# Twenty products of zeros before the first real product of thread 0, in a graph stack on eight cores

**Trace summary.** One profiled execution on the slowest core, in us unless ns is written; L12 is line 12 of the kernel. 1 busy time (PEld: TensorE's weight loads), 2 busy tenths in 40 slices (PEclk: granted clock), 3 DMA queues, 4 the chain that ended last, 5 costly groups with the idle time before them and its releaser, 6 DMA issues. The chain is left out here.

```text
span 262.0 us, 6051 instructions; the slowest of 8 cores (259.9 to 262.0 us)
## 1 busy us (share of the span) xinstructions
PE 239.1 (91%) x2196; PEld 160.8 (61%) x2196; DVE 206.2 (79%) x584; ACT 173.9 (66%) x462; POOL 49.9 (19%) x70
## 2 busy tenths in 40 slices
PE   6599999999999999999999999998999999999700
PEld 6488646446465544645566876986576687788500
DVE  0469786948555567785999999999799899997994
ACT  2347376767753566346489999994469999998310
POOL 1004714030120213123152000002027000001342
PEclk9689999999999999999999999999999999999985
DMA  5898000040212004000333300000142310000004
GB/s 116 255 324 303 29 1 0 20 64 20 60 23 60 0 14 69 0 1 3 125 117 120 124 4 3 3 1 4 63 160 78 126 61 4 3 3 4 0 0 160
DMA packets 18381, 16.51 MB, mean 63 GB/s; under 512 B 9904, under 2 KB 16176, under 8 KB 18224
## 3 DMA queue, kind: packets, MB, share of 16 engines
q1 hardware_dynamic: 18352, 16.14, 21.1%
HBM read 6.69 MB, written 1.05 MB: 30 GB/s over the span
## 5 line engine op out<-in xcount | busy, mean ns | idle before, releaser
L670 ACT ACTIVATE p_sb<-sp,s_min 128x256 f32<-128x256 f32 x128 | 63.4, 500 | 1.4 <-DVE s_min L918 1.3
L918 DVE CUSTOM_DVE_ANT_0 sp<-bank,neg_mask 128x256 f32<-128x256 f32 x128 | 47.4, 418 | 3.5 <-issue 2.5
L527 PE MATMUL bank<-ident,p_sb 128*128 128x128 f32 x256 | 34.8, 275 | 0.4 <-DVE pt L944 0.2
L527 PEld LDWEIGHTS bank<-ident,p_sb 128*128 128x128 f32 x256 | 28.8, 140 | 3.1 <-issue 1.2
L944 DVE COPY pt<-bank 128x512 f32<-128x512 f32 x40 | 26.5, 683 | 1.6 <-PE bank L527 1.3
L999 POOL TENSOR_TENSOR keep<-tz,hF 128x512 f32<-128x512 f32 x12 | 15.5, 1315 | 63.1 <-ACT tz L615 63.1
L266 PE MATMUL bank<-af_hi,W_hi 128*128 128x512 f16 x72 | 27.3, 379 | 0.0
L267 PE MATMUL bank<-af_hi,W_lo 128*128 128x512 f16 x72 | 27.3, 379 | 0.0
L670 ACT ACTIVATION_READ_ACCUMULATOR p_sb<-sp,s_min 128x1 f32 x128 | 24.6, 192 | 0.0
L497 PE MATMUL bank<-ks,qs 96*128 96x256 f16 x128 | 23.6, 274 | 1.0 <-DVE s_min L918 0.6
L259 PE MATMUL bank<-W_hi,xn_hi 128*128 128x256 f16 x64 | 18.6, 291 | 4.0 <-DVE W_lo L1139 4.0
(11 more groups left out here) (150 smaller groups left out, 555.7 us busy)
## 6 DMA issues: line engine op xcount, KB each, us to landing
raw_b<-in_weights SPq DMA_DIRECT2D x1, 2304.0 KB, 17.5
qs<-q_hi SPq DMA_DIRECT2D x16, 128.0 KB, 2.3
ks<-k_hi SPq DMA_DIRECT2D x16, 128.0 KB, 2.3
raw_a<-in_weights SPq DMA_DIRECT2D x3, 512.0 KB, 9.3
rows<-in_x SPq DMA_DIRECT2D x4, 256.0 KB, 7.9
raw_a<-in_weights SPq DMA_DIRECT2D x4, 256.0 KB, 7.6
qs<-q_lo SPq DMA_DIRECT2D x8, 128.0 KB, 2.4
ks<-k_lo SPq DMA_DIRECT2D x8, 128.0 KB, 2.3
```

Of the source, the lines that this page charges most:

```text
L527: last = nc.tensor.transpose(bank[:, i * P:(i + 1) * P], T.p_sb[:, u % 3, j, m * P:(m + 1) * P], ident[:, :])
L670: nc.scalar.activation(T.p_sb[:, u % 3, j, :], T.sp[:, u % 3, j, :], ACT.Exp, bias=T.s_min[:, u % 3, j:j + 1], scale=-1.0, accum_out=T.sum ...
L918: V.tensor_tensor_reduce(out=T.sp[:, u % 3, j, :], in0=T.SC[:, j * N:(j + 1) * N], in1=neg_mask[:, L, r % KT, :], scale=1.0 / (WS * WS), s ...
```

**Old kernel.**

| what | value |
|---|---|
| time, median of 3 | 263.99 us (263.68 to 303.12) |
| profiled execution, its time | 263.82 us |
| its span, slowest core (core 7) | 262.0 us |
| spans of cores 0 to 7 | 260.4, 260.7, 261.9, 260.5, 260.7, 259.9, 260.6, 262.0 us |
| mean granted clock, cores 0 to 7 | 0.976, 0.984, 0.977, 0.974, 0.982, 0.979, 0.979, 0.971 |
| TensorE matmul busy | 239.1 us (91%), 2196 products |
| VectorE, ScalarE, GpSimd busy | 206.2, 173.9, 49.9 us |

**Task.**

```python
x = layernorm(x + (adj @ x) @ W0 + b0)
x = layernorm(x + gated_gnn(x, adj, adj, T=3))      # 3 steps of z, r, tanh gates
x = layernorm(x + attention(x, mask=adj, 8 heads))
x = layernorm(x + attention_with_inner_norm(x, mask=adj, 8 heads))
```

**Change tried.** Ahead of the wait for the adjacency's split, slot 0 of thread 0 now waits for the first half of `x` to land, runs 8 products of zeros, waits for the adjacency to land, and runs 12 more. They write a bank of thread 1 (`TH[1].X[1]`), which is the one that the first 44 write. Each product is 128 x 128 fp16, as in the helper that was there already.

```diff
 WARM_UP = 44
+WHILE_SPLIT = (8, 12)
...
             if k in (0, 1) and part == 0:
 
 
+                if T.i == 0 and k == 0:
+                    pe.wait_ge(T.S["x_loaded"], 16)
+                    idle_products(TH[1].X[1], WHILE_SPLIT[0])
+                    pe.wait_ge(chunk_loaded[CHUNK_OF["adjT"]], 16)
+                    idle_products(TH[1].X[1], WHILE_SPLIT[1])
                 weights(pe, "adjT")
                 pe.wait_ge(T.S["xn_lo"], k + 1)
                 for t in range(KT):
```

**Outcome.** The edit cost 1.1% of the run time.

The changed kernel took 266.85 us (median of 4; 266.21 to 271.68) against 263.84 us before: a ratio of 1.0113, 95% interval 1.0082 to 1.0144. It is slower by about 3 us, and the prediction had 263.5 us, 262.6 to 264.4. In the execution of 271.68 us the cores of one die had a lower clock than in the others, and the ratio leaves it out.

A forecast was written before the change was run, and what follows sets the result against it. The prediction took a core to be bound by its loads where the change acts; of core 7's gain of about 1.5 us the slowest-core metric keeps about 0.4 us of 263.9, giving 263.5 us, range 262.6 to 264.4.

The forecast's parts named there:

- The 20 products fit into the idle time ahead of the first real product.: Start of core 7: 8 products take 0.8 us and 12 take 1.2 us, ending before the first real product at 9.30.
- The clock should stay full.: Start of core 7: the longest idle stretch falls to 1.1 us, so the granted clock should not fall to half.
- 1.3 to 1.8 us are gained on the core that was cold.: Core 7's adjacency products: 2.6 us instead of 5.1, partly taken back by bias row and splits, leaving 1.3 to 1.8 us.
- 7 products started per us against 12: Core 7 before the change: at 13 to 14 us, at half clock, 7 products started per us, against 12 later.
- The sum of 5.1 us: Core 7 before the change: time of the 24 adjacency products, forecast to fall to about 2.6 us.
- The metric keeps about 0.4 us of it, 263.5 us.: Whole kernel, timed by its slowest core: of core 7's gain of about 1.5 us, about 0.4 us of 263.9 is kept.
- The path that I gave for a slower kernel: At the start: added products hold up the first real product by 1 us, no core's clock is kept, 264.8 us.

**Why the prediction was wrong.**

The main cause of the measured 3 us is that 40 more instructions on TensorE moved the fetches of its code, with two effects. The larger, 2.1 us of the profiled execution, is inside the program: the longest span went from 262.0 to 264.1 us. On four of eight cores the fetch of one block began 1.2 to 1.3 us behind the issue of the k_hi copies of the last attention layer (DMA copies of the high fp16 parts of the keys; k_lo is the rest of them), and with it the next issue of SyncE, that of the k_lo copy, took 1.8 to 2.5 us in place of 0.6. TensorE waited 0.9 to 1.7 us for that copy, on one core followed by 3.4 us at half clock. Those four cores span 264.1, 264.1, 261.6 and 261.8 us, the other four 261.7 us at most, no more than the slowest core before (262.0). The smaller, 0.9 us, is behind the program: an eighteenth block of code is fetched 1.7 to 1.8 us after the last instruction on all eight cores, before on one, and the time less the longest span went from 1.8 to 2.7 us.

With the added products kept and the first batch cut by 20, so that the count of instructions is that of before, both effects are gone and the kernel took 264.0 us against 264.1. With 40 mere waits inside the gated steps and no product added it took 266.4 against 264.0 us; in its profiled execution the slowest core, one with the same late k_lo copy, stands 2.0 us above the next, and the block behind the last instruction is there on all cores. With 20 instructions more in place of 40 there was no late k_lo copy, the longest span was that of before, and the 0.6 us that it lost are in the time behind the last instruction. With 60 more, the eighteenth block came inside the program, k_lo was waited for on two cores for 0.8 us, and nothing was lost (263.9 against 264.0 us).

The Trainium skill, in "Runtime: NRT & Kernel Launch", section "Instruction fetch mechanics", says that code comes in blocks of 16 KiB, 256 instructions, by a DMA queue that the sequencer drives, and that the cost of a block is mostly hidden. The trace agrees on the size (queue 8 carries 0.28 MB in 17 packets, 16 KB each). On the cost, it is hidden on the cores where the block comes beside q_lo; where it came beside k_lo a core's last quarter grew by up to 3.3 us, and behind the last instruction it went with 0.9 us.

Point by point:

- **"The 20 products fit into the idle time ahead of the first real product."** Right where the loads are late: with landings at 6.02 and 8.03 us the first real product started 0.06 us behind the split. On early cores they ended behind the split, as forecast: on core 3 the adjacency's split ended at 6.51 us and the first real product started at 6.96.
- **"The clock should stay full."** Right on seven cores over the first 18 us; on the core with the latest adjacency it fell to half all the same, from about 7.5 to 10.9 us. It fell between the first 8 and the next 12 products: the 8 took 0.62 us, not 0.8, and left 1.39 us of idleness, not 1.1; the 12 then took 1.46 us at half clock, not 1.2.
- **"1.3 to 1.8 us are gained on the core that was cold."** Mis-sized: nothing was left of it. (The "7 products started per us against 12" count those that overlap the stretch; 5 and 10 started. The sum of 5.1 us doesn't hang on them: on core 7 the 24 products ran from 9.30 to 14.40 us.) With the clock full on all eight cores over the first 30 us (the kernel with 24 + 8 + 12 products), a sum of GpSimd's at three quarters of the program starts at 195.9 us on average, against 195.7 before, where four cores were cold. What TensorE gained ahead went into a longer wait at the transposes of the first layer norm: in that kernel it waits 0.65 us there on average, against 0.32 before, and the first of them starts at 20.6 us in both. In the changed kernel the waits of core 0 there, before 0.2 us, are

```profile
PE bank L316 <- DVE rows L740: 2.1, 2, 2.0
```

  and behind that wait the clock fell to half on this core, from about 21 to 25 us. The windows of core 0 of the changed kernel:

```profile
19.00:20.00 1.00, 0.00 (x0) 0.00 (x0) 0.93 (x3) 0.34 (x1) 1.00 (x2) 1.00 0.86 262
20.00:21.00 1.00, 0.16 (x2) 0.19 (x3) 1.00 (x3) 0.57 (x2) 0.89 (x1) 1.00 1.07 369
21.00:22.00 1.00, 1.00 (x8) 1.00 (x8) 1.00 (x3) 0.85 (x3) 0.00 (x0) 0.68 0.91 319
22.00:24.00 2.00, 2.00 (x11) 1.40 (x10) 2.00 (x4) 2.00 (x5) 0.00 (x0) 0.50 0.86 316
```

- **"The metric keeps about 0.4 us of it, 263.5 us."** This step failed. It took the rest of the program, 240 us of it, and its end to run as before once the start was settled. The sum had no term for what added instructions do to everything behind them: the longest span grew by 2.1 us, most of it in the last quarter, and 0.9 us came behind the last instruction. The path that I gave for a slower kernel (products that hold up the start by 1 us, 264.8 us) was the wrong one: the loss is 200 us later. With the count put back the time lies inside the forecast's range (264.0 us, ratio 0.9984), but its interval holds 1 and the average core reaches three quarters of the program no earlier than before, so that would have been luck and no proof of the 0.4 us.

What stays open: why the fetch near 202 us came early on four cores of the changed kernel and late on four, with the same code on all. Counted in products of the kernel before, it came behind 1555 or 1556 of them on those four and behind 1582 to 1584 on the others, where before it came behind 1582 to 1589: it moved by about 28 products or not at all, and not by 20. Open too are why 60 instructions more made it early on only two cores, what the block behind the last instruction holds, and how a fetch holds up an issue of SyncE. That fetch and issue go together is seen in the traces (all eleven cores with an early fetch, in four kernels, waited for k_lo, 0.7 us or more, and none of the other 53 by as much as 0.5 us at that place), and that the count decides is shown; the link between packet and issue inside the DMA hardware wasn't tried. Core 0 of the changed kernel also reached three quarters of the program at 197.7 us, 2.1 later than before, which no test took apart.

**What to carry to other kernels.**

Instructions that cost nothing where they stand can cost elsewhere: they can move the later code fetches of that engine against the program, and add one at its end. When a small edit changes the time by about a per cent, look for the packets of kind "instruction" beside the longest DMA issues, before and after, compare the time with the longest span for what lies behind the last instruction, and try the same edit with the instruction count held constant (20 products fewer in another idle stretch did it here). And a full clock is worth only what the next wait doesn't take: look what TensorE meets first once it is early.

**What the runs showed of the hardware.**

- A DMA issue of SyncE is stretched when a 16 KB block of TensorE's code is fetched beside it. That of k_lo, 0.60 us otherwise, took 1.8 to 2.5 us on four cores of the changed kernel and 1.5 to 2.3 us on five cores of the other kernels; on two more with an early fetch it took 0.60 us and TensorE waited 0.8 to 0.9 us all the same, on one of them behind a pair of k_hi issues stretched from 1.25 to 2.40 us. In the kernel before it happened to q_lo (1.24 to 1.64 us on five cores), at no cost.
- When a block of TensorE's code is fetched behind the last instruction, 1.7 to 1.8 us after it on the changed kernel, the time less the longest span is 2.4 to 2.9 us in place of 1.8.
- Waits for a semaphore that is already set hold TensorE for about 57 ns per instruction (40 of them, two waits each, 2.3 us), and count as instructions for the code fetch: the sixth fetch of the trace came behind 703 to 706 products before, behind 680 to 684 with the 40 waits at the start, and behind 700 to 704 with the 20 added products, of which 680 to 684 are products of the kernel before.
- After the first 15 us, a wait of 1.5 to 2.0 us on a busy TensorE was followed by 3.4 us at half clock on four cores (core 0 near 21 us and core 2 near 206 us of the changed kernel, core 2 of the kernel with waits inside the steps, core 7 near 21 us of the kernel with 54 products in the first batch), and waits of 0.7 to 1.4 us near 204 us by none. Other waits of 1.5 to 1.9 us near 18 us, on other cores, were not followed by it either, so the length of the wait alone doesn't tell.
